# Half-size query and key projections, routing in single steps, one reciprocal, and later splits and loads in an attention and expert layer

**Profiler page.** The page is one execution under the profiler, slowest core; times in us unless marked ns, Lnnn a source line. Parts: engine busy times, 40 slices in busy tenths (PEclk is TensorE's granted clock), DMA queues, the critical chain, the costliest instruction groups (busy, mean ns, idle before and its releaser), DMA issues. The chain is left out here.

```text
span 1236.2 us, 23019 instructions
## 1 busy us (share of the span) xinstructions
PE 1127.2 (91%) x7050; PEld 551.0 (45%) x7053; DVE 944.1 (76%) x1344; ACT 803.8 (65%) x1595; POOL 680.7 (55%) x983
## 2 busy tenths in 40 slices
PE   5799999999989989989998988889999999999986
PEld 2222222222222222222222222248998999999952
DVE  6778999999999999999999999955435554443335
ACT  1378788778878877878888777764444443335536
POOL 4224356666676576676766655565655433333335
PEclk7899999999999999999999999999999999999999
DMA  6533343343444435344443434353434433321146
GB/s 176 150 105 105 109 120 111 105 139 108 125 117 114 131 96 142 115 114 119 135 111 107 130 102 143 98 115 83 87 77 94 96 75 80 73 69 43 41 154 263
DMA packets 170073, 138.42 MB, mean 112 GB/s; under 512 B 84563, under 2 KB 146647, under 8 KB 169952
## 3 DMA queue, kind: packets, MB, share of 16 engines
q1 hardware_dynamic: 160064, 117.22, 35.6%
q0 software_dynamic: 8688, 18.14, 4.4%
q10 hardware_dynamic: 1200, 1.57, 0.5%
HBM read 94.59 MB, written 42.19 MB: 111 GB/s over the span
## 5 line engine op out<-in xcount | busy, mean ns | idle before, releaser
L788 ACT ACTIVATE probs_sb<-ring_ps 128x512 f32<-128x512 f32 x1024 | 558.1, 598 | 154.6 <-PE ring_ps L601 146.3
L974 DVE TENSOR_REDUCE rowmax_sb<-mx_ps 128x4 f32<-128x2048 f32 x256 | 585.1, 2285 | 41.1 <-PE mx_ps L590 38.1
L601 PE MATMUL ring_ps<-region_sb 74*128 74x512 bf16 x1024 | 315.7, 388 | 2.2 <-ACT probs_sb L788 2.1
L613 PE MATMUL acc_ps<-probs_sb,values_sb 128*32 128x512 f32 x2048 | 273.2, 606 | 0.6 <-DVE TN_sb L983 0.6
L1533 POOL DMA_INDIRECT y_d<-probs_sb,values_sb x135 | 132.4, 981 | 197.1 <-DVE probs_sb L1272 168.2
L601 PEld LDWEIGHTS ring_ps<-region_sb 74*128 74x128 bf16 x1024 | 78.9, 97 | 319.3 <-ACT probs_sb L788 252.3
L890 ACT ACTIVATE xT_sb<-region_sb 128x512 f32 x78 | 49.1, 630 | 190.4 <-PE mx_ps L716 189.0
L590 PE MATMUL mx_ps<-k_maxima_sb,q_maxima_sb 32*128 32x512 bf16 x1024 | 101.9, 388 | 73.4 <-DVE rowmax_sb L974 73.4
L1461 POOL DMA_INDIRECT rows_d<-sent_sb,pos_sb x128 | 126.3, 987 | 44.6 <-issue 42.8
L1280 DVE TENSOR_TENSOR probs_sb<-mx_ps,probs_sb 128x1024 f32<-128x1024 f32 (+1 forms) x78 | 84.3, 1081 | 76.4 <-PE mx_ps L716 76.4
L732 PE MATMUL ring_ps<-region_sb,probs_sb 128*128 x1080 | 136.1, 278 | 3.4 <-DVE probs_sb L1280 2.4
(11 more groups left out here) (180 smaller groups left out, 1161.9 us busy)
## 6 DMA issues: line engine op xcount, KB each, us to landing
region_sb<-k_parts_d SPq DMA_DIRECT2D x64, 288.0 KB
region_sb<-q_parts_d SPq DMA_DIRECT2D x60, 288.0 KB
k_parts_d<-k_parts_sb SPq DMA_DIRECT2D x48, 256.0 KB
k_maxima_sb<-k_parts_d SPq DMA_DIRECT2D x256, 32.0 KB, 2.9
probs_sb<-y_d SPq DMA_DIRECT2D x32, 256.0 KB, 4.9
q_maxima_sb<-q_parts_d SPq DMA_DIRECT2D x244, 32.0 KB, 3.2
values_sb<-rows_d SPq DMA_DIRECT2D x57, 132.0 KB, 2.2
q_parts_d<-q_parts_sb SPq DMA_DIRECT2D x16, 384.0 KB, 2.8
```

Of the source, the lines that this page charges most:

```text
L601: nc.tensor.matmul(bank, KS[b % 2][0:KR + MR, h, P * c:P * (c + 1)], QS[b % 2][0:KR + MR, h, :], start=True, stop=True).then_inc(s_ring_re ...
L613: last = nc.tensor.matmul(acc_ps[VW * j:VW * (j + 1), 0, :], VE[b % 2][:, c, HG * g + j, :], PT[u % 2][:, j, c, :], start=(c == 0), stop=( ...
L788: nc.scalar.activation(PT[u % 2][:, i // QC, i % QC, :], ring_bank("st", u, i), ACT.Exp, scale=SCALE).then_inc(s_ring_done, 1)
L974: V.tensor_reduce(rowmax[u % 2][:, :].rearrange("p (j c) -> p j c", c=QC)[:, :, c], mx_ps[:, :, :], axis=AXX, op=ALU.max, negate=True).the ...
```

**Old kernel.**

| | us |
|---|---|
| median of 3 runs (lowest to highest) | 1236.9 (1236.66 to 1239.46) |
| the profiled execution's own time | 1237.96 |
| its span in the trace | 1236.2 |
| busy TensorE / VectorE | 1127.2 / 944.1 |
| busy ScalarE / GpSimd | 803.8 / 680.7 |
| stretch 448 to 496 us: busy TensorE / VectorE / ScalarE / GpSimd | 43.70 / 46.08 / 38.16 / 32.66 of 48.00 |
| stretch 860 to 1236 us: busy TensorE / VectorE | 360.63 / 165.83 of 376.00 |

**Reference program.**

```python
def _L0_attn_ref(x, Wq, bq, Wk, bk, Wv, bv, Wo, bo):
    Q, K, V = heads(x @ Wq.T + bq), heads(x @ Wk.T + bk), heads(x @ Wv.T + bv)
    probs = softmax(einsum('bhqd,bhkd->bhqk', Q, K) / sqrt(dk))
    intervened = probs.at[:, :, :, 0].set(0.0)
    intervened = intervened / clip(intervened.sum(axis=-1, keepdims=True), 1e-09, None)
    combined = probs + 0.5 * (intervened - probs)
    return einsum('bhqk,bhkd->bhqd', combined, V) ... @ Wo.T + bo

def _L0_ffn_ref(x, gate_w, w1, w2, w3):
    routing_weights, selected = phi_routing(x @ gate_w.T)     # two of 8 experts, masks by a jitter factor
    wte = zeros((T, E)).at[arange(T)[:, None], selected].add(routing_weights)
    for e in range(E):
        h = silu(x @ w1[e].T) * (x @ w3[e].T)
        out = out + wte[:, e:e + 1] * (h @ w2[e].T)
    ...
x = layernorm(x + _L0_attn_ref(x, ...))
x = layernorm(x + _L0_ffn_ref(x, ...))
```

**Change tried.** The query and key projections are made as two halves of 256 columns each, at four places instead of two, with two half-size ScalarE evictions. The twenty routing operations are dealt out one by one over eight gaps. VectorE takes one reciprocal, of the product of the two sums, and GpSimd makes the two inverses by products. The layer-norm statistics are taken in two parts, the first a step earlier. The split of the queries moves to period 1, after the normalisation; the row counts and the split of the keys move to period 2, ahead of the scatter and the residual sum. Stores of the parts and the loads of score operands come a period later.

```diff
-        BEHIND = {(1, 1): ("px", -2), (1, 3): ("v0", 1), (1, 5): ("v1", 1), (2, 5): ("wo0", -1), (2, 7): ("wo1", -1),
-                  (3, 1): ("q", 3), (3, 5): ("k", 3)}
-        ONCE = {(-2 * NG, 0): ("gc", 0), (-2 * NG + 1, 0): ("gw", 0)}
-        ROUTE = {(0, 0): 0, (0, 2): 1, (0, 4): 2, (1, 4): 3, (2, 0): 4, (2, 4): 5}
+        BEHIND = {(0, 3): ("k1", 2), (1, 3): ("v0", 1), (1, 5): ("v1", 1), (1, 7): ("px", -2),
+                  (2, 5): ("wo0", -1), (2, 7): ("wo1", -1), (3, 3): ("q0", 3), (3, 5): ("q1", 3), (3, 7): ("k0", 3)}
+        ONCE = {(-2 * NG, 4): ("gc", 0), (-2 * NG + 1, 0): ("gw", 0)}
+        ROUTE = {(0, 0): range(0, 3), (0, 2): range(3, 6), (0, 4): range(6, 9), (1, 0): range(9, 10), (1, 4): range(10, 13),
+                 (2, 0): range(13, 16), (2, 4): range(16, 19), (3, 0): range(19, 20)}
...
-                if g == 1 and is_seq(b + 2):
-                    store_parts(b + 2, 0)
                 if g == 2:
                     if is_seq(b + 2):
-                        store_parts(b + 2, 1)
+                        store_parts(b + 2, 0)
...
+                if g == 3 and 0 < b + 2 < NB:
+                    store_parts(b + 2, 1)
...
-                if is_unit(p + 6):
-                    load_qk(p + 6)
+                if is_unit(p + 5):
+                    load_qk(p + 5)
...
+                    last = nc.tensor.matmul(bank[:, 0:L // 2], (wq_sb if name[0] == "q" else wk_sb)[:, :],
+                                            xT_sb[b % 2][:, half(name)], start=True, stop=True)
...
+            def second_sums(b):
+                dve.wait_ge(s_acc_drained, NG * (b + 1))
+                dve.wait_ge(s_norm, NORM * b)
+                V.scalar_tensor_tensor(out=recips[:, 1, :], in0=SUMS[:, :, 2 * DK], scalar=1e-9, in1=SUMS[:, :, 2 * DK + 1],
+                                       op0=ALU.mult, op1=ALU.max).then_inc(s_norm, 1)
+            def reciprocals(b):
+                dve.wait_ge(s_norm, NORM * b + 2)
+                V.reciprocal(recips[:, 0, :], recips[:, 0, :]).then_inc(s_norm, 1)
...
                     if is_seq(b - 1):
-                        if (g, k) in ((1, 0), (1, 2)):
-                            reciprocals(b - 1, k // 2)
+                        if (g, k) == (1, 0):
+                            second_sums(b - 1)
+                        elif (g, k) == (1, 2):
+                            reciprocals(b - 1)
                         elif (g, k) == (2, 2):
                             attn_to_rows(b - 1)
+                        elif (g, k) == (3, 0):
+                            ln_stats(b - 1, range(0, 2))
                         elif (g, k) == (3, 2):
-                            ln_stats(b - 1)
+                            ln_stats(b - 1, range(2, 4))
+                            ln_moments(b - 1, range(0, 1))
                         elif (g, k) == (3, 4):
-                            ln_moments(b - 1)
+                            ln_moments(b - 1, range(1, 4))
...
+            def product_of_sums(b):
+                pool.wait_ge(s_norm, NORM * b + 1)
+                G.tensor_tensor(product, second, z, ALU.mult).then_inc(s_norm, 1)
...
                 pool.wait_ge(s_norm, NORM * b + 3)
+                G.tensor_tensor(inverse2, product, z, ALU.mult).then_inc(s_norm, 1)
+                pool.wait_ge(s_norm, NORM * b + 4)
+                G.tensor_tensor(product, product, second, ALU.mult).then_inc(s_norm, 1)
+                G.tensor_tensor(by_head(T2), SUMS[:, :, DK:2 * DK], per_head(2), ALU.mult).then_inc(s_norm, 1)
+                pool.wait_ge(s_norm, NORM * b + 6)
                 G.tensor_tensor(by_head(T1), SUMS[:, :, 0:DK], per_head(0), ALU.mult).then_inc(s_norm, 1)
-                G.tensor_tensor(by_head(T2), SUMS[:, :, DK:2 * DK], per_head(1), ALU.mult).then_inc(s_norm, 1)
-                pool.wait_ge(s_norm, NORM * b + 5)
+                pool.wait_ge(s_norm, NORM * b + 7)
...
+                if g == 1 and is_seq(b - 1):
+                    product_of_sums(b - 1)
...
-                        pool.wait_ge(s_rt, RT * (b - 2) + 12)
+                        pool.wait_ge(s_rt, RT * (b - 2) + 9)
                     if is_seq(b - 1):
                         add_bo(b - 1)
-                    if is_seq(b + 2):
-                        split_qk(b + 2, 0)
                 if g == 1:
                     if is_seq(b - 1):
                         normalise(b - 1)
+                    if is_seq(b + 2):
+                        split_qk(b + 2, 0)
+                if g == 2:
                     if is_seq(b - 2):
                         count_rows(b - 2)
                     if is_seq(b + 2) and b + 2 > 0:
                         split_qk(b + 2, 1)
-                if g == 2:
                     if is_seq(b - 3):
                         scatter(b - 3, 1)
                     if is_seq(b - 1):
                         residual(b - 1)
```

More of the change, by code:

```diff
@@ L117, in layer @@
         TN = sb("TN", [P, NG, L // VW, VW])
-        recips = sb("recips", [P, 2, NG * QC * HG])
+        recips = sb("recips", [P, 3, NG * QC * HG])
         T1, T2 = (sb(n, [P, NG, L // VW, DK]) for n in ("T1", "T2"))
@@ L299, in layer @@
                         ring_count += 1
-        TAIL_RING = {(1, 1): ("px", NB - 2), (4, 0): ("wo0", NB - 1), (4, 1): ("wo1", NB - 1),
+        TAIL_RING = {(1, 1): ("px", NB - 2), (5, 0): ("wo0", NB - 1), (5, 1): ("wo1", NB - 1),
                      (15, 1): ("px", NB - 1)}
@@ L308, in layer, with half @@
             ring_count += 1
+        def half(name):
+            return slice(L // 2 * int(name[1]), L // 2 * (int(name[1]) + 1))
         def bank_of(n):
@@ L381, in layer @@
         SPARE, SENT = 16, 16 * 2 * QC
-        NORM, LN, RT, SENT_STEPS, OFFS = 6, 2 * QC, 20, QC + 3, QC + 1
+        NORM, LN, RT, SENT_STEPS, OFFS = 8, 2 * QC, 20, QC + 3, QC + 1
         block = ctx.enter_context(nc.Block())
@@ L473, in _ @@
                     load_x(b - 1)
-                if g == 1 and is_seq(b + 2):
-                    store_parts(b + 2, 0)
                 if g == 2:
                     if is_seq(b + 2):
-                        store_parts(b + 2, 1)
+                        store_parts(b + 2, 0)
+                    if b + 2 == 0:
+                        store_parts(0, 1)
                     if 2 < b + 3 < NB:
                         load_xT(b + 3)
+                if g == 3 and 0 < b + 2 < NB:
+                    store_parts(b + 2, 1)
                 if (b, g) in ((-2, 2), (-1, 0)):
@@ L625, in behind @@
                 bank = ring_bank(name, b)
[L626 to L630, removed]
+                if name in ("q0", "q1", "k0", "k1"):
+                    if name == "q0":
+                        pe.wait_ge(s_xT[b % 2], 16 * (b // 2 + 1))
+                    last = nc.tensor.matmul(bank[:, 0:L // 2], (wq_sb if name[0] == "q" else wk_sb)[:, :],
+                                            xT_sb[b % 2][:, half(name)], start=True, stop=True)
                 elif name == "gc":
@@ L801, in behind @@
                 bank = ring_bank(name, b)
-                if name in ("q", "k"):
-                    which = int(name == "k")
+                if name in ("q0", "q1", "k0", "k1"):
+                    which = int(name[0] == "k")
                     if b > 0:
                         act.wait_ge(*split_done(b - 1, which))
-                    done = nc.scalar.activation(full[which][:, :], bank, ACT.Identity, bias=(bq_sb, bk_sb)[which][:, 0:1])
+                    done = nc.scalar.activation(full[which][:, half(name)], bank[:, 0:L // 2], ACT.Identity,
+                                                bias=(bq_sb, bk_sb)[which][:, 0:1])
                 elif name == "gc":
@@ L955, in _ @@
             clear(0)
-            dve.wait_ge(s_ring_done, ring_at["k", 0] + 1)
+            dve.wait_ge(s_ring_done, ring_at["k1", 0] + 1)
             exact, parts = full[1], qk_parts[1]
@@ L980, in sums_by_query @@
                 if g == 0 and b > 0:
-                    dve.wait_ge(s_norm, NORM * (b - 1) + 5)
+                    dve.wait_ge(s_norm, NORM * (b - 1) + 7)
                 dve.wait_ge(s_pv_ready, u + 1)
@@ L1003, in attn_to_rows, with ln_stats, ln_moments @@
                 V.transpose(attnT[:, :], attn[:, :, :, :].rearrange("p c g d -> p (c g d)")).then_inc(s_at, 1)
-            def ln_stats(b):
+            def ln_stats(b, chunks):
                 dve.wait_ge(s_ysum, b + 1)
-                for c in range(QC):
+                for c in chunks:
                     V.bn_stats(stats[:, c, :], ysum[:, c, :]).then_inc(s_ln, 1)
-            def ln_moments(b):
+            def ln_moments(b, chunks):
                 if b > 0:
                     dve.wait_ge(s_sent_step, SENT_STEPS * (b - 1) + QC)
-                for c in range(QC):
+                for c in chunks:
                     dve.wait_ge(s_ln, LN * b + c + QC)
@@ L1024, in per_choice, with route @@
                 return x.unsqueeze(1).to_broadcast([P, 2, QC, E])
-            def route(rb, part):
```

(124 more changed lines are left out.)

**Predicted.** VectorE's row-maximum reductions were taken to pace the attention stage. Per sequence -1.6 + 1.55 + 0.5 = about +0.45 us, times 14 sequences +6 us, gave 1243 us, range 1218 to 1259.

**Effect.** Slower: a run takes 1.3% more time than it did.

The changed kernel took 1255.1 us (median of 9 runs, 1248.35 to 1260.17) against 1237.83 us for the kernel before in the same sessions: a ratio of 1.0132, 95% interval 1.0107 to 1.0157. It is 17 us slower. One run of the kernel before took 1312.65 us and is not in the ratio.

What follows compares the result with a forecast made beforehand.

Steps and rivals of the forecast that it cites:

- What bounds the stage: Attention stage: VectorE's row-maximum reductions set the pace, 2.86 us per undisturbed step, about 0.57 us of it hiding other work.
- The gains: Half-size projections and thinner routing and post-key-projection steps on VectorE: 1.6 us per sequence won.
- The half query projection: Full query projection held VectorE up 1.14 us where about 0.57 us is normal; halves should fit.
- The late residual sum: GpSimd's row counts and key split delay its residual sum; VectorE's layer-norm statistics wait about 1.55 us per sequence.
- The terms listed for the end of the sum: GpSimd's key split ending at 508.08, second-period maxima split (509.80), scatters 4.9 us, residual sum 1.5 us: end near 521.5.
- The collision in period 1: Second period: three VectorE tensor-tensors beside three GpSimd normalisation operations, perhaps 0.5 us more per sequence.
- +0.45 us per sequence: Net change per sequence: -1.6 us of gains, +1.55 us waiting for the residual sum, +0.5 us for the collision.
- The other side: GpSimd reaches the residual sum in time, second-period collision unchanged: 1.6 us times 14 won, about 1215 us; chance of faster 0.36.

**Why the prediction was right about the direction and too low by 12 us.**

**The main cause of the outcome.** In the gap after the third reduction of period 1, three routing operations on VectorE met a normalisation on GpSimd. The step from that row-maximum reduction to the next rose from 3.68 to 4.34 us; TensorE idled 1.43 us in it (1.15 us before), and in 8 of 13 sequences its clock then fell to 1.2 GHz for some microseconds. Of the 15.4 us that these 13 sequences lost against the kernel before, about 11 are such falls (one of the nine behind another wait) and about 4 are the longer steps less the shorter ones. With the three operations dealt to other gaps and all else of the change kept, the kernel took 1224.74 us, 0.95% less than before; as the change was written it took 1255.1 us. So this one placement costs 30 us, and the rest of the change gains 12 us or more. With the placement kept, but TensorE's idle time filled by unused matmuls, the kernel took 1246.99 us.

**What bounds the stage: right.** The forecast took VectorE's reductions as the pace, with 2.86 us an undisturbed step and about 0.57 us of it free for other work. With the three operations moved, the step without extra work is 2.86 us, and most others lie between 2.76 and 2.91 us.

**The gains, 1.6 us per sequence forecast: right in size.** In a sequence without a fall of the clock the thinner steps of routing, sums, statistics and key projection gained 1.15 us (3.23 to 3.07, 2.97 to 2.79 and 2.97 to 2.80 us in period 0, 2.94 to 2.80 and 2.93 to 2.85 us in periods 1 and 2, 2.99 to 2.88 and 3.07 to 2.76 us in period 3; the forecast read the first of these steps as 3.21 us). The half query projection is worth 0.63 us more once the statistics no longer wait: that step was 3.43 us before and 2.80 us with the scatters moved behind the residual sum.

**The late residual sum, 1.55 us forecast: right mechanism, smaller.** The statistics waited 1.18 us for the sum, since VectorE came later too: by the long step in period 1, and by a routing operation in period 2 that ran into the key split (0.64 us in place of 0.2). The terms listed for the end of the sum add up to 521.2 us, not 521.5; the issue gap of 0.3 us ahead of the first scatter makes up the difference. Moving the scatters behind the sum brought the wait to nothing and the time from 1255.1 to 1246.47 us.

**The collision in period 1, "perhaps 0.5 us": right mechanism, 0.66 us for the step.** The mask took 0.75 us and the factor 1.31 us where 0.19 and 0.21 are normal. When GpSimd was held until VectorE was done, the same three operations took 0.18, 0.19 and 0.22 us in the same gap, so it is GpSimd beside them and not the number of operations. The Trainium skill says in "SBUF — State Buffer", section "SBUF: two separate sides", that VectorE and GpSimd share a pair of ports under an exclusive lock: a VectorE operation in a two-port mode, or one with two SBUF inputs beside a GpSimd operation that reads SBUF, and the GpSimd operation block each other for a whole instruction. The trace agrees: the factor of 0.21 us lasted 1.31 us and ended within 0.1 us of GpSimd's addition.

**What the sum lacked: a term for the clock.** The forecast added +0.45 us per sequence and stopped there; a full sequence without a fall took 0.4 us more (48.52 against 48.11 us), so that sum was good, and the direction came from it. It was applied as if TensorE's matmuls kept their speed however long they wait. They did not: 51 us of the run past its start went by at the lower clock, which cost about 11 us in the sequences and probably the 2 us at the turn to the experts (446.2 us from the last reduction to the end with a fall there; 444.4 us without one, when GpSimd was held; 444.0 us before). With TensorE's idle time filled by seven unused matmuls, the long step unchanged, the clock stayed at 1.00 from 100 to 790 us and the kernel took 1246.99 us. That 1255.1 us still lies below the upper end of the range, 1259 us, is luck: nothing in the forecast allowed for the falls. The Trainium skill, in "TensorE: Matmul & The Clock Gate", "Part 1: The HAM clock gate", knows two levels, 1.2 and 2.4 GHz, and lets recent activity choose; the granted clock of 0.50 and 1.00 here agrees. The profile before shows the place, with an idle time of 1.15 us and the clock at 1.00, but no row of it shows what a longer idle time there does, so this term could not be priced from it.

**The other side, about 1215 us if the residual sum came in time and the collision stayed as it was:** neither came true. The variant with the operations moved, which still has the wait for the residual sum, came to 1224.74 us. One without either was not run; moving the scatters behind the sum took 1.28 us off an undisturbed sequence (48.52 to 47.24 us), so 11 sequences less that much would give about 1211 us, an estimate that leaves the turn to the experts as it is.

What stays open: why the clock fell in 8 of 13 sequences with the same idle time and not in all. The length of the idle time alone does not say it, since idle times of 2.31 us brought a fall in only 4 of 11 sequences. The runs show only that no fall follows that place when it is filled.

**What to carry to other kernels.**

Before small VectorE operations are moved to even out its gaps, look at what GpSimd runs in each gap: here an operation of 0.2 us beside a GpSimd tensor-tensor of 1.3 us lasted until that one ended, and three in a row met two of them. Where TensorE is nearly busy all the time, count an added wait twice: once as itself, and once for the clock that may fall after it (here 0.66 us in each long step, and about 11 us in all for the falls), which then slows the engine that had slack. Work moved ahead on an in-order engine delays all that is behind it, so follow the list to the next thing that the pacing engine waits for.

**What the runs showed of the hardware that was not expected.**

The clock fell after short idle times of a busy engine: behind idle times of 1.43 us in 8 of 13 sequences of the changed kernel and 7 of 13 with the scatters moved, behind 2.31 us in 4 of 11 with GpSimd held, but in none of the sequences of the kernel before, which idles 1.15 us at the same place, and in none of eight sequences of the changed kernel behind the 1.07 or 1.08 us for which TensorE idles as the residual sum is waited for. Adding unused work to TensorE therefore made a kernel 8 us faster (1255.1 to 1246.99 us).

In the trace, VectorE and GpSimd changed places between instructions: after the mask had waited out one GpSimd multiplication, the next VectorE operation of 0.19 us got through at once, GpSimd's addition came out as 1.34 us in place of 1.27, and the third VectorE operation then waited for all of it. VectorE's transposes of 128x512 elements took their usual 0.70 or 0.71 us where they overlapped a GpSimd subtraction, for 0.28 us at 519.92 us after and for 0.58 us at 505.58 us before.
